# The closing products with W_t: from two fp32 matmuls a tile to three fp32r passes over high and low parts

## The chip, the cores and the metric

The kernel runs on all 8 cores of one Trainium2 chip. Each core computes 1024 of the 8192 output rows and exchanges nothing with the others. The metric is the device time of one launch in microseconds (us), that of the slowest core.

## The reference

One graph attention layer, a residual and a layer norm. `x` is 8192x256, `adj` is 8192x8192 (int32, 0 or 1, symmetric, diagonal set), `W` is 256x256, `a1` and `a2` have 256 elements.

```python
h = x @ W.T
src = h @ a1
dst = h @ a2
e = leaky_relu(src[:, None] + dst[None, :], negative_slope=0.2)
e = where(adj == 0, -9e15, e)
h_prime = softmax(e, axis=1) @ h
out = layernorm(x + h_prime, axis=-1)
```

Since `softmax(e) @ h` is `(softmax(e) @ x) @ W.T`, the kernel sums up the weighted rows of `x` over all 8192 nodes first and multiplies by `W.T` (called W_t) once, at the end. That last product is what the change is about.

## The kernel before, in words

**The loop.** A core walks over 64 blocks of 128 nodes. For each block b VectorE makes the unnormalised weights `w` (128 nodes x 1024 rows, L562) and adds `w` times the node's factor to the row sums (`sum_ps`, L596). TensorE adds the product of the block's `x` (turned: 256 features) and `w` to `acc`, which lies in PSUM as 2 halves of the core's rows x 2 halves of the features x 512. Of four blocks three are done in three fp32r passes (`pe_pass`, L741): ScalarE rounds `w` to `w_hi` (L486), GpSimd subtracts, `w_lo = w - w_hi` (L405), `x` is split in the same way, and TensorE forms x_hi w_hi, x_lo w_hi and x_hi w_lo. The other blocks (`WHOLE`, L59, block 63 among them) are done with one fp32 matmul for each piece (`pe_whole_block`, L755); the trace shows each fp32 matmul as two records, each fp32r matmul as one.

**The end of the loop.** TensorE does the last block's first half of rows (h=0), then turns the row sums with 8 small fp32 matmuls (L805), then does the second half (h=1), and then the closing products (`pe_products`, L777 to L791, first for h=0 and then for h=1). ScalarE copies `row_sum_parts` (L497), loads the table for the square root, copies half 0 of `acc` into `y` as soon as TensorE has ended it (L504), and half 1 in the same way.

**The closing products.** A half has 4 tiles of 128 rows. A tile's product is `y` (128 features x 128 rows, the weights that are loaded) times W_t (128 features x 256, the streamed operand), over two halves of the features: 2 fp32 matmuls. The products go to four places in two tensors of PSUM, `sum_ps` and `row_ps`; a tile of half 1 waits until the tile four before it has been read.

**The epilogue on the other engines.** Tiles 0 and 2 are divided by their row sums on ScalarE (L523) and added to the residual `res` on GpSimd (L414); the other six are done by VectorE in one instruction each (L641). Then VectorE takes the statistics of pairs of tiles (L669, L672), ScalarE the square root (L511), VectorE the reciprocal and the offset (L626, L628), ScalarE normalises (L529), for the last pair VectorE does (L632), and SyncE sends out each pair (L352). Before the first tile VectorE also reads the turned row sums (L647) and makes a few small tests on them, which end with a maximum at L659. The tests decide whether a second, general round runs; it doesn't with these inputs.

**What sets the order.** Each engine's list of instructions is written by hand and run in that order, and engines wait on counting semaphores (`wait_ge`). So what matters of an inserted instruction is where it stands in its engine's list: `vec_epilogue` (L644) for VectorE, `act_round` (L496 to L516) for ScalarE, `pool_residual` (L410) for GpSimd, `pe_round` (L793) and `pe_products` for TensorE. All transfers here are issued by SyncE.

Of the kernel before, what the change touches and what calls it, by code (L numbers as in the profile page):

```python
# [30 lines left out]
F32 = mybir.dt.float32  # L31
F32R = mybir.dt.float32r
I32 = mybir.dt.int32
U32 = mybir.dt.uint32
ALU = mybir.AluOpType
# [4 lines left out]
P = 128  # L40
N = 8192
F = 256
FK = F // P
# [4 lines left out]
HALVES = 2  # L48
# [51 lines left out]
def gat_kernel(nc, x, adj, x_rows, x_rows_t, W_a, W_t, out):  # L100
# [4 lines left out]
    with ExitStack() as ctx:  # L105
        def sb(name, shape, dt=F32):
            return ctx.enter_context(nc.sbuf_tensor(name, shape, dt))

        def sem(name):
            return ctx.enter_context(nc.semaphore(name))  # L110
# [3 lines left out]
        w = sb("w", [P, RING, ROWS])  # L114
# [8 lines left out]
        node_v = sb("node_v", [P, BLOCKS])  # L123
        w_a = sb("w_a", [P, FK, F + 2])
        w_t = sb("w_t", [P, FK, F])
        src_vec = sb("src_vec", [P, FK, 2])
        dst_vec = sb("dst_vec", [P, F])
        rows_t = sb("rows_t", [P, FK, ROWS])
# [21 lines left out]
        turned_sums = sum_ps[:, ROWS - 2 * TILES:ROWS].rearrange("p (t c) -> p t c", c=2)  # L150
        count = acc[:, 0, 1, 0:2]

        y = w[:, 0:HALVES, :].rearrange("p h (k n) -> p h k n", k=FK)

        def product_ps(t):

# [30 lines left out]
        sums_copied = sem("sums_copied")  # L187
        sums_turned = sem("sums_turned")
        sums_read = sem("sums_read")
        y_ready = sem("y_ready")  # L190
        product_ready = sem("product_ready")
        product_act = sem("product_act")
        product_vec = sem("product_vec")
# [214 lines left out]
                    pool_x_lo(pool, r, X_HI_AT[b])  # L408

        def pool_residual(pool, r):  # L410
            pool.wait_ge(res_loaded, 16 * (r + 1))
            for t in ACT_TILES:
                wait_product_used(pool, r, t)
                nc.gpsimd.tensor_tensor(res[:, t, :], res[:, t, :], divided[:, ACT_TILES.index(t), :],  # L414
                                        ALU.add).then_inc(res_pool, 1)
# [57 lines left out]
        def act_round(act, r):  # L473
            if r == 1:
                act_scale_x(act, 1, 0)
                act_x_hi(act, 1, 0)
                act_scale_x(act, 1, 1)
            for b in range(BLOCKS):
                if r == 1:
                    act.wait_ge(arg_ready, b + 1)  # L480
                    nc.scalar.activation(w[:, b % RING, :], w[:, b % RING, :], ACT.Exp).then_inc(exp_ready, 1)
                if b not in WHOLE:
                    act.wait_ge(w_ready, r * BLOCKS + b + 1)
                    if made_before(r, b, RING) > 0:
                        act.wait_ge(block_done, made_before(r, b, RING))
                    nc.scalar.copy(w_hi[:, b % RING, :], w[:, b % RING, :]).then_inc(hi_ready, 1)  # L486

                if b in SCALE_AT:
                    act_scale_x(act, r, SCALE_AT[b])
                if b in X_HI_AT:  # L490
                    act_x_hi(act, r, X_HI_AT[b])
                if r == 0:
                    for m, part in DOTS_AT.get(b, ()):
                        act_dst(act, m, part)

            act.wait_ge(summed, (r + 1) * BLOCKS)  # L496
            nc.scalar.copy(row_sum_parts[:, :], sum_ps[:, :]).then_inc(sums_copied, 1)  # L497
            nc.scalar.preload_act_table(ACT.Sqrt)
            for h in range(HALVES):
                if h == 0:  # L500
                    act.wait_ge(half_done, r + 1)
                else:
                    act.wait_ge(block_done, (r + 1) * BLOCKS)
                nc.scalar.copy(y[:, h, :, :], acc[:, h, :, :]).then_inc(y_ready, 1)  # L504
            act.wait_ge(row_sum_ready, r + 1)
            act_divide(act, r, 0)
            act_divide(act, r, 1)
            for g in range(NORMS):
                act.wait_ge(var_ready, r * NORMS + g + 1)
                part = norm_tiles(g)  # L510
                nc.scalar.activation(std[:, 0, part], mean_var[:, part, 1], ACT.Sqrt,  # L511
                                     bias=eps[:, 0:1]).then_inc(std_ready, 1)
                if g + 1 < NORMS:
                    act_normalise(act, r, g)
                if g + 2 < NORMS:
                    act_divide(act, r, g + 2)  # L516
# [119 lines left out]
        def vec_residual(dve, r, g):  # L636

            for t in range(TILES)[norm_tiles(g)]:
                if t in VEC_TILES:
                    dve.wait_ge(product_ready, r * TILES + t + 1)  # L640
                    nc.vector.scalar_tensor_tensor(res[:, t, :], product_ps(t), row_sum[:, 1, t:t + 1],  # L641
                                                   res[:, t, :], ALU.mult, ALU.add).then_inc(product_vec, 1)

        def vec_epilogue(dve, r, norm):  # L644
            dve.wait_ge(sums_turned, r + 1)

            nc.vector.tensor_scalar(row_sum[:, 0, :], turned_sums[:, :, 0], NO_SUM, None, ALU.max  # L647
                                    ).then_inc(sums_read, 1)
            dve.wait_ge(sums_read, r + 1)
            nc.vector.reciprocal(row_sum[:, 1, :], row_sum[:, 0, :]).then_inc(row_sum_ready, 1)  # L650
            dve.wait_ge(row_sum_ready, r + 1)
            if r == 0:

                norm(nc.vector.tensor_reduce(worst[:, 3:4], row_sum[:, 0, :], AX.X, ALU.min))
                for n, (bound, op) in enumerate(((Q_MOST, ALU.is_gt), (Q_LEAST, ALU.is_lt), (SAFE, ALU.is_gt),
                                                 (NO_SUM, ALU.is_le))):
                    last = nc.vector.tensor_scalar(found[:, n:n + 1], worst[:, n:n + 1], bound, None, op)
                norm(last)
                nc.vector.reduce_max(found[:, 4:5], found[:, 0:4], AX.X).then_inc(worst_ready, 1)  # L659
            dve.wait_ge(res_loaded, 16 * (r + 1))  # L660
            vec_residual(dve, r, 0)
            for g in range(NORMS):
                tiles = range(TILES)[norm_tiles(g)]
                for t in tiles:
                    if t in ACT_TILES:
                        dve.wait_ge(res_pool, r * len(ACT_TILES) + ACT_TILES.index(t) + 1)
                    else:
                        wait_product_used(dve, r, t)
                    last = nc.vector.bn_stats(bn[:, t, :], res[:, t, :])  # L669
                norm(last)  # L670
                for t in tiles:
                    last = nc.vector.bn_aggr(mean_var[:, t, :], bn[:, t, :])  # L672
                last.then_inc(var_ready, 1)

                if g + 1 < NORMS:
                    vec_residual(dve, r, g + 1)
                vec_finish(dve, r, g, norm)
            if r == 0:
                dve.wait_ge(worst_counted, 1)
                nc.vector.tensor_scalar(unsafe[:, :], count[:, 0:1], 0.0, None, ALU.is_gt).then_inc(flag_ready, 1)  # L680
# [95 lines left out]

        def pe_products(pe, r, h):  # L777

            pe.wait_ge(y_ready, r * HALVES + h + 1)
            for t in range(h * HALF_TILES, (h + 1) * HALF_TILES):  # L780
                if h >= 1:
                    wait_product_used(pe, r, t - HALF_TILES)
                elif t == 1 and r == 0:
                    pe.wait_ge(row_q_tested, 1)
                elif t == HALF_TILES - 1:
                    pe.wait_ge(sums_read, r + 1)
                at = slice((t % HALF_TILES) * P, (t % HALF_TILES + 1) * P)
                for k in range(FK):
                    last = nc.tensor.matmul(product_ps(t), y[:, h, k, at], w_t[:, k, :], start=(k == 0),  # L789
                                            stop=(k == FK - 1))  # L790
                last.then_inc(product_ready, 1)  # L791

        def pe_round(pe, r):  # L793
            if r == 1:
                pe.wait_ge(y_ready, HALVES)
            for b in range(BLOCKS - TAIL):
                pe_block(pe, r, b, range(HALVES)).then_inc(block_done, 1)

            for b in range(BLOCKS - TAIL, BLOCKS):
                last = pe_block(pe, r, b, (0,))  # L800
            last.then_inc(half_done, 1)

            pe.wait_ge(sums_copied, r + 1)
            for t in range(TILES):
                last = nc.tensor.matmul(turned_sums[:, t, :], row_sum_parts[:, t * P:(t + 1) * P],  # L805
                                        ones[:, 0:2], start=True, stop=True)
            last.then_inc(sums_turned, 1)
            for b in range(BLOCKS - TAIL, BLOCKS):
                pe_block(pe, r, b, (1,)).then_inc(block_done, 1)
            if r == 0:  # L810
                pe.wait_ge(w_t_loaded, 16)
            pe_products(pe, r, 0)
            pe_products(pe, r, 1)
            if r == 0:

                pe.wait_ge(worst_ready, 1)
                nc.tensor.matmul(count, ones[:, :], found[:, 4:5].to_broadcast([P, 2]),
                                 start=True, stop=True).then_inc(worst_counted, 1)
# [56 lines left out]
```

## Time and profile before

Three runs took 226.76 to 227.41 us, with a median of 227.37 us. The profiled execution took 226.62 us; the span of its slowest core, from the first to the last instruction, is 224.8 us (the eight cores: 223.4 to 224.8 us). All rows are those of this core.

| engine | busy us | share of the span | instructions |
|---|---|---|---|
| TensorE, matmul (PE) | 208.9 | 93% | 772 |
| TensorE, weight load (PEld) | 144.4 | 64% | 772 |
| VectorE (DVE) | 185.9 | 83% | 196 |
| ScalarE (ACT) | 128.5 | 57% | 304 |
| GpSimd (POOL) | 140.6 | 63% | 69 |

Times in rows are us from the start of the span; "L789" is line 789 of the kernel before. Busy shares are means over the whole span; the change touches only the last 20 us or so, and there the shares are others: the loop's last VectorE work ends before 203 us, and from then on TensorE works beside copies and small instructions. Records of matmuls overlap (they are pipelined), so the cost of one in a row of many is the distance between starts, not its duration.

### The profile page before, as it was taken

To read this page: it belongs to the slowest core of one execution; us is meant where nothing else is said; L and a number is where in the kernel's file an instruction comes from. 1 tells how busy PE (TensorE), PEld (TensorE's weight loads), DVE (VectorE), ACT (ScalarE), POOL (GpSimd) and SP (SyncE) were. 2 spreads that over 40 slices of the span, in tenths; PEclk is the share of its full clock that TensorE was granted. 3 is DMA by queue.
4 is the path that set the end of the run, shared out by engine and by line. 5 is a ranking of instruction groups with operands and counts; after the bars stand their busy time and mean duration, and the time that the engine had idled before them with its cause. 6 is when DMAs were issued, how large, how long until landed. Compare 5 with 4: busy or idle time off the path is not lost.

```text
span 224.8 us, 2637 instructions; the slowest of 8 cores (223.4 to 224.8 us)
## 1 busy us (share of the span) xinstructions
PE 208.9 (93%) x772; PEld 144.4 (64%) x772; DVE 185.9 (83%) x196; ACT 128.5 (57%) x304; POOL 140.6 (63%) x69
## 2 busy tenths in 40 slices
PE   8498979999999999999999999999999999999950
PEld 6144346476767676777767676858585858587740
DVE  0238999798989898989898989898989999790581
ACT  2332869575766666666666666666666672341360
POOL 0034157787878787868787787878696989900200
PEclk9979999999999999999999999999999999999985
DMA  6999999999989899485746996846575700000023
GB/s 163 178 325 331 346 335 352 312 347 335 313 290 300 275 271 279 157 202 176 203 170 187 264 311 208 208 150 206 160 212 148 225 17 0 3 0 0 0 93 102
DMA packets 13891, 45.83 MB, mean 204 GB/s; under 512 B 1328, under 2 KB 3888, under 8 KB 12976
## 3 DMA queue, kind: packets, MB, share of 16 engines
q1 hardware_dynamic: 13872, 45.62, 66.7%
q8 instruction: 7, 0.11, 0.2%
q14 instruction: 12, 0.10, 0.1%
HBM read 44.57 MB, written 1.05 MB: 203 GB/s over the span
## 4 chain that ended last, share of the span: by engine, by line
PE 77%; DMA 7%; SPq 4%; DVE 4%; POOL 3%; issue 2%; ACT 1%; POOLq 0%; DVEq 0%
PE acc L741 52%; PE acc L755 23%; DMA adj_sb<-adj 7%; POOL w_lo L405 3%; SPq L346 2%; SPq L342 2%; DVE res L641 1%; PE sum_ps L789 1%; PE row_ps L789 1%; PE sum_ps L805 1%; DVE bn L669 1%; DVE sum_ps L596 1%; ACT res L529 0%; DVE x_work L294 0%; SPq L359 0%
## 5 line engine op out<-in xcount | busy, mean ns | idle before, releaser
L405 POOL TENSOR_TENSOR w_lo<-w,w_hi 128x1024 fp32r<-128x1024 f32 x46 | 109.8, 2397 | 37.9 <-ACT w_hi L486 26.9
L562 DVE SCALAR_TENSOR_TENSOR w<-row_ps,node_q,adj_sb 128x1024 f32<-128x1024 f32 x63 | 80.5, 1278 | 2.4 <-PE acc L755 1.5
L486 ACT CAST w_hi<-w 128x1024 fp32r<-128x1024 f32 x46 | 48.3, 1051 | 59.7 <-DVE w L562 59.7
L596 DVE SCALAR_TENSOR_TENSOR sum_ps<-w,node_v,sum_ps 128x1024 f32<-128x1024 f32 x63 | 80.6, 1280 | 0.2
L755 PE MATMUL acc<-w,x_whole 128*128 128x512 f32 x144 | 65.1, 593 | 0.3 <-ACT x_whole L464 0.3
L741 PE MATMUL acc<-w_hi,x_hi 128*128 128x512 f32 x184 | 55.3, 422 | 1.3 <-ACT w_hi L486 1.3
L741 PE MATMUL acc<-w_lo,x_hi 128*128 128x512 f32 x184 | 49.8, 392 | 1.4 <-POOL w_lo L405 1.4
L741 PE MATMUL acc<-w_hi,x_lo 128*128 128x512 f32 x184 | 49.2, 389 | 0.0
L755 PEld LDWEIGHTS acc<-w,x_whole 128*128 128x128 f32 x144 | 27.1, 190 | 28.7 <-issue 25.4
L741 PEld LDWEIGHTS acc<-w_hi,x_hi 128*128 128x128 f32 x184 | 34.3, 188 | 15.9 <-issue 10.0
L741 PEld LDWEIGHTS acc<-w_lo,x_hi 128*128 128x128 f32 x184 | 34.2, 188 | 10.3 <-POOL w_lo L405 3.4
L741 PEld LDWEIGHTS acc<-w_hi,x_lo 128*128 128x128 f32 x184 | 34.5, 188 | 7.3
L301 POOL TENSOR_TENSOR x_lo<-x_work,x_hi 128x768 fp32r<-128x768 f32 (+1 forms) x16 | 28.5, 1780 | 5.9 <-ACT x_hi L471 5.9
L442 ACT ACTIVATE x_work<-x_work 128x256 f32<-128x256 f32 x64 | 26.0, 407 | 7.7 <-DVE x_work L294 7.7
L294 DVE TENSOR_TENSOR x_work<-x_sb,dst_vec 128x1024 f32<-128x1024 f32 (+1 forms) x16 | 19.8, 1240 | 11.7 <-POOL x_lo L301 9.6
L464 ACT ACTIVATE x_work<-x_sb,node_v 128x256 f32<-128x256 f32 x45 | 19.5, 497 | 0.0
L471 ACT CAST x_hi<-x_work 128x768 fp32r<-128x768 f32 (+1 forms) x16 | 12.9, 804 | 0.2
L442 ACT ACTIVATION_READ_ACCUMULATOR x_work<-x_work 128x1 f32 x64 | 12.0, 187 | 0.0
L414 POOL TENSOR_TENSOR res<-res,divided 128x256 f32<-128x256 f32 x2 | 1.5, 726 | 14.8 <-ACT divided L523 14.8
L294 POOL TENSOR_TENSOR x_work<-x_sb,dst_vec 128x512 f32<-128x512 f32 x1 | 1.3, 1265 | 13.8 <-DMA x_sb<-x 13.8
L734 PE MATMUL row_ps<-rows_t,src_vec 128*128 128x512 f32 x8 | 5.4, 810 | 3.7 <-DMA rows_t<-x_rows_t 3.7
L464 ACT ACTIVATE x_whole<-x_sb,node_v 128x256 f32<-128x256 f32 x15 | 7.4, 493 | 0.0
(55 smaller groups left out, 68.3 us busy)
## 6 DMA issues: line engine op xcount, KB each, us to landing
adj_sb<-adj SPq DMA_DIRECT2D x64, 512.0 KB, 6.2
x_sb<-x SPq DMA_DIRECT2D x7, 1024.0 KB, 13.7
rows_t<-x_rows_t SPq DMA_DIRECT2D x2, 512.0 KB, 7.0
res<-x_rows SPq DMA_DIRECT2D x1, 1024.0 KB, 12.2
out<-res SPq DMA_DIRECT2D x4, 256.0 KB, 2.2
x_sb<-x SPq DMA_DIRECT2D x2, 256.0 KB, 8.8
x_sb<-x SPq DMA_DIRECT2D x1, 512.0 KB, 11.6
w_a<-W_a SPq DMA_DIRECT2D x1, 258.0 KB, 2.7
```

The costliest lines, as they stand in the source:

```text
L294: ops.tensor_tensor(work(m), x_blocks(m), dst_vec[:, :].unsqueeze(1).broadcast_to([P, len(batch(m)), F]), ALU.mult).then_inc(made, 1)
L301: nc.gpsimd.tensor_tensor(x_place(x_lo, m), part_work(m), x_place(x_hi, m).bitcast(F32), ALU.subtract).then_inc(x_lo_ready, 1)
L405: nc.gpsimd.tensor_tensor(w_lo[:, b % RING, :], w[:, b % RING, :], w_hi[:, b % RING, :].bitcast(F32), ALU.subtract).then_inc(lo_ready, 1)
L442: last = nc.scalar.activation(work(m)[:, k, :], work(m)[:, k, :], ACT.Copy, accum_out=dst[:, b:b + 1])
L464: last = nc.scalar.activation(to, x_sb[:, b, :], ACT.Copy, scale=node_v[:, b:b + 1])
L471: nc.scalar.copy(x_place(x_hi, m), part_work(m)).then_inc(x_hi_ready, 1)
L486: nc.scalar.copy(w_hi[:, b % RING, :], w[:, b % RING, :]).then_inc(hi_ready, 1)
L562: nc.vector.scalar_tensor_tensor(w[:, b % RING, :], row_ps[:, :], node_q[:, b:b + 1], adj_block(b).bitcast(U32), ALU.max, ALU.min).then_in ...
L596: made = nc.vector.scalar_tensor_tensor(sum_ps[:, :], w[:, b % RING, :], v, sum_ps[:, :], ALU.mult, ALU.add)
L734: last = nc.tensor.matmul(row_ps[:, at], src_vec[:, k, 0:1].to_broadcast([P, P]), rows_t[:, k, at], start=(k == 0), stop=(k == FK - 1))
L741: last = nc.tensor.matmul(acc[:, h, f, :], x_part[:, b % X_RING, f * P:(f + 1) * P], w_part[:, b % RING, h * BANK:(h + 1) * BANK], start=F ...
L755: last = nc.tensor.matmul(acc[:, h, f, :], x_whole[:, WHOLE.index(b) % WHOLE_SLOTS, f * P:(f + 1) * P], w[:, b % RING, h * BANK:(h + 1) * ...
```

## The change

`y` is no longer stored as one fp32 array over `w`, but as `y_hi` (fp32r, over two slots of `w_hi`) and `y_lo` (fp32r, over two slots of `w_lo`). ScalarE's copy of a half of `acc` now writes `y_hi`, and a new VectorE instruction for each half subtracts, `y_lo = acc - y_hi`. W_t is split once: ScalarE rounds it to `w_t_hi` ahead of its copy of the row sums, GpSimd makes `w_t_lo = w_t - w_t_hi` after its last `w_lo`. Each tile's product is now 6 fp32r matmuls (y_hi w_t_hi, y_hi w_t_lo, y_lo w_t_hi, each over two halves of the features) in place of 2 fp32 ones. TensorE's products wait for `y_lo` in place of `y`, and for `w_t_lo` in place of the load of W_t.

```diff
@@ -123,6 +123,8 @@
         node_v = sb("node_v", [P, BLOCKS])
         w_a = sb("w_a", [P, FK, F + 2])
         w_t = sb("w_t", [P, FK, F])
+        w_t_hi = sb("w_t_hi", [P, FK, F], F32R)
+        w_t_lo = sb("w_t_lo", [P, FK, F], F32R)
         src_vec = sb("src_vec", [P, FK, 2])
         dst_vec = sb("dst_vec", [P, F])
         rows_t = sb("rows_t", [P, FK, ROWS])
@@ -150,7 +152,8 @@
         turned_sums = sum_ps[:, ROWS - 2 * TILES:ROWS].rearrange("p (t c) -> p t c", c=2)
         count = acc[:, 0, 1, 0:2]
 
-        y = w[:, 0:HALVES, :].rearrange("p h (k n) -> p h k n", k=FK)
+        y_hi = w_hi[:, 0:HALVES, :].rearrange("p h (k n) -> p h k n", k=FK)
+        y_lo = w_lo[:, 0:HALVES, :].rearrange("p h (k n) -> p h k n", k=FK)
 
         def product_ps(t):
 
@@ -187,7 +190,10 @@
         sums_copied = sem("sums_copied")
         sums_turned = sem("sums_turned")
         sums_read = sem("sums_read")
-        y_ready = sem("y_ready")
+        y_hi_ready = sem("y_hi_ready")
+        y_lo_ready = sem("y_lo_ready")
+        w_t_hi_ready = sem("w_t_hi_ready")
+        w_t_lo_ready = sem("w_t_lo_ready")
         product_ready = sem("product_ready")
         product_act = sem("product_act")
         product_vec = sem("product_vec")
@@ -408,6 +414,10 @@
                     pool_x_lo(pool, r, X_HI_AT[b])
 
         def pool_residual(pool, r):
+            if r == 0:
+                pool.wait_ge(w_t_hi_ready, 1)
+                nc.gpsimd.tensor_tensor(w_t_lo[:, :, :], w_t[:, :, :], w_t_hi[:, :, :].bitcast(F32),
+                                        ALU.subtract).then_inc(w_t_lo_ready, 1)
             pool.wait_ge(res_loaded, 16 * (r + 1))
             for t in ACT_TILES:
                 wait_product_used(pool, r, t)
@@ -493,6 +503,9 @@
                     for m, part in DOTS_AT.get(b, ()):
                         act_dst(act, m, part)
 
+            if r == 0:
+                act.wait_ge(w_t_loaded, 16)
+                nc.scalar.copy(w_t_hi[:, :, :], w_t[:, :, :]).then_inc(w_t_hi_ready, 1)
             act.wait_ge(summed, (r + 1) * BLOCKS)
             nc.scalar.copy(row_sum_parts[:, :], sum_ps[:, :]).then_inc(sums_copied, 1)
             nc.scalar.preload_act_table(ACT.Sqrt)
@@ -501,7 +514,7 @@
                     act.wait_ge(half_done, r + 1)
                 else:
                     act.wait_ge(block_done, (r + 1) * BLOCKS)
-                nc.scalar.copy(y[:, h, :, :], acc[:, h, :, :]).then_inc(y_ready, 1)
+                nc.scalar.copy(y_hi[:, h, :, :], acc[:, h, :, :]).then_inc(y_hi_ready, 1)
             act.wait_ge(row_sum_ready, r + 1)
             act_divide(act, r, 0)
             act_divide(act, r, 1)
@@ -641,7 +654,14 @@
                     nc.vector.scalar_tensor_tensor(res[:, t, :], product_ps(t), row_sum[:, 1, t:t + 1],
                                                    res[:, t, :], ALU.mult, ALU.add).then_inc(product_vec, 1)
 
+        def vec_y_lo(dve, r, h):
+
+            dve.wait_ge(y_hi_ready, r * HALVES + h + 1)
+            nc.vector.tensor_tensor(y_lo[:, h, :, :], acc[:, h, :, :], y_hi[:, h, :, :].bitcast(F32),
+                                    ALU.subtract).then_inc(y_lo_ready, 1)
+
         def vec_epilogue(dve, r, norm):
+            vec_y_lo(dve, r, 0)
             dve.wait_ge(sums_turned, r + 1)
 
             nc.vector.tensor_scalar(row_sum[:, 0, :], turned_sums[:, :, 0], NO_SUM, None, ALU.max
@@ -657,6 +677,7 @@
                     last = nc.vector.tensor_scalar(found[:, n:n + 1], worst[:, n:n + 1], bound, None, op)
                 norm(last)
                 nc.vector.reduce_max(found[:, 4:5], found[:, 0:4], AX.X).then_inc(worst_ready, 1)
+            vec_y_lo(dve, r, 1)
             dve.wait_ge(res_loaded, 16 * (r + 1))
             vec_residual(dve, r, 0)
             for g in range(NORMS):
@@ -776,7 +797,7 @@
 
         def pe_products(pe, r, h):
 
-            pe.wait_ge(y_ready, r * HALVES + h + 1)
+            pe.wait_ge(y_lo_ready, r * HALVES + h + 1)
             for t in range(h * HALF_TILES, (h + 1) * HALF_TILES):
                 if h >= 1:
                     wait_product_used(pe, r, t - HALF_TILES)
@@ -785,14 +806,15 @@
                 elif t == HALF_TILES - 1:
                     pe.wait_ge(sums_read, r + 1)
                 at = slice((t % HALF_TILES) * P, (t % HALF_TILES + 1) * P)
-                for k in range(FK):
-                    last = nc.tensor.matmul(product_ps(t), y[:, h, k, at], w_t[:, k, :], start=(k == 0),
-                                            stop=(k == FK - 1))
+                for n, (y_part, w_t_part) in enumerate(((y_hi, w_t_hi), (y_hi, w_t_lo), (y_lo, w_t_hi))):
+                    for k in range(FK):
+                        last = nc.tensor.matmul(product_ps(t), y_part[:, h, k, at], w_t_part[:, k, :],
+                                                start=(n == 0 and k == 0), stop=(n == 2 and k == FK - 1))
                 last.then_inc(product_ready, 1)
 
         def pe_round(pe, r):
             if r == 1:
-                pe.wait_ge(y_ready, HALVES)
+                pe.wait_ge(y_lo_ready, HALVES)
             for b in range(BLOCKS - TAIL):
                 pe_block(pe, r, b, range(HALVES)).then_inc(block_done, 1)
 
@@ -808,7 +830,7 @@
             for b in range(BLOCKS - TAIL, BLOCKS):
                 pe_block(pe, r, b, (1,)).then_inc(block_done, 1)
             if r == 0:
-                pe.wait_ge(w_t_loaded, 16)
+                pe.wait_ge(w_t_lo_ready, 1)
             pe_products(pe, r, 0)
             pe_products(pe, r, 1)
             if r == 0:
```

## Rows read from the trace of the kernel before

**Rows 1.** The chain of waits that ended last: start us, us, what; x is records.

```profile
195.95 8.17 PE acc L741 x36
204.12 1.72 PE acc L755 x4
205.84 1.68 PE sum_ps L805 x16
207.51 1.82 PE acc L755 x4
209.34 0.86 PE sum_ps L789 x4
210.20 1.73 PE row_ps L789 x8
211.93 0.88 PE sum_ps L789 x4
212.83 0.48 DVE res L641
...
219.07 0.73 DVE res L632 x2
```

**Rows 2.** Timeline of ScalarE: start us, us, engine, line, operation; in brackets idle before.

```profile
200.06 1.01 ACT L497 COPY row_sum_parts<-sum_ps 128x1024 f32<-128x1024 f32 x1 [5.55 <-DVE sum_ps L596]
205.87 1.01 ACT L504 COPY w<-acc 128x1024 f32<-128x1024 f32 x1 [3.50 <-PE acc L755]
209.38 1.01 ACT L504 COPY w<-acc 128x1024 f32<-128x1024 f32 x1 [2.49 <-PE acc L755]
210.30 0.47 ACT L523 ACTIVATE divided<-sum_ps,row_sum 128x256 f32<-128x256 f32 x1
```

**Rows 3.** Timeline of VectorE, from the loop's last weights to the last residual.

```profile
196.15 1.28 DVE L562 SCALAR_TENSOR_TENSOR w<-row_ps,node_q,adj_sb 128x1024 f32<-128x1024 f32 x1 [1.52 <-PE acc L755]
197.35 2.67 DVE L596 SCALAR_TENSOR_TENSOR sum_ps<-w,node_v,sum_ps 128x1024 f32<-128x1024 f32 x2
...
207.63 0.17 DVE L647 TENSOR_SCALAR row_sum<-sum_ps 128x8 f32<-128x8 f32 x1 [5.23 <-PE sum_ps L805]
...
208.63 0.16 DVE L659 TENSOR_REDUCE found<-found 128x1 f32<-128x4 f32 x1
211.17 0.48 DVE L641 SCALAR_TENSOR_TENSOR res<-row_ps,row_sum,res 128x256 f32<-128x256 f32 x1 [2.38 <-PE row_ps L789]
...
212.46 0.25 DVE L672 BATCH_NORM_AGGREGATE mean_var<-bn 128x2 f32<-128x6 f32 x2
...
214.28 0.25 DVE L672 BATCH_NORM_AGGREGATE mean_var<-bn 128x2 f32<-128x6 f32 x2
214.44 0.45 DVE L641 SCALAR_TENSOR_TENSOR res<-sum_ps,row_sum,res 128x256 f32<-128x256 f32 x1
...
216.78 0.48 DVE L641 SCALAR_TENSOR_TENSOR res<-sum_ps,row_sum,res 128x256 f32<-128x256 f32 x1
```

**Rows 4.** Timeline of GpSimd and SyncE: last low part, first residual, load of W_t.

```profile
194.59 2.37 POOL L405 TENSOR_TENSOR w_lo<-w,w_hi 128x1024 fp32r<-128x1024 f32 x1
...
210.92 0.73 POOL L414 TENSOR_TENSOR res<-res,divided 128x256 f32<-128x256 f32 x1 [13.96 <-ACT divided L523]
...
122.11 0.43 SPq L373 DMA_DIRECT2D w_t<-W_t  x1
```

**Rows 5.** Timeline of TensorE: first weight load and last records of the products.

```profile
208.75 0.19 PEld L789 LDWEIGHTS sum_ps<-w_t,w 128*128 128x128 f32 x1 [0.24 <-issue]
...
215.39 1.22 PE L789 MATMUL sum_ps<-w_t,w 128*128 128x256 f32 x4
```

**Rows 6.** One window of TensorE: stretch, length, busy (records), granted clock, DMA share, GB/s.

```profile
214.50:215.00 0.50, 0.50 (x4) 0.81 0.00 0
```

**Rows 7.** Groups by shape, whole span: count, busy us, mean ns, idle before.

```profile
L604 DVE TENSOR_SCALAR x_whole<-x_sb,node_v 128x256 f32<-128x256 f32 x3 | 1.0, 347 | 1.5 <-ACT node_v L448 1.5
L294 POOL TENSOR_TENSOR x_work<-x_sb,dst_vec 128x512 f32<-128x512 f32 x1 | 1.3, 1265 | 13.8 <-DMA x_sb<-x 13.8
```

## The prediction

> **What bounds the kernel now.** Over the whole span the page puts TensorE first, but the change lies in the last 16 us, so I read the chain of waits there. It runs through TensorE without a gap: the loop's last fp32r passes, the last block in two halves with the turned row sums between them, then the products of tiles 0 to 3, until 212.81 [rows 1]. There it crosses to VectorE, which does the residual of tile 3 at 212.83, and never goes back to TensorE: from tile 4 on no product is on the chain, which stays with VectorE and ScalarE to the last normalisation at 219.07 [rows 1]. So of the eight products only the first four set the end, and the last tile's residual starts at 216.78 [rows 3] because VectorE has come to it. The timelines of VectorE, ScalarE and GpSimd then say where there is room: VectorE idles 5.23 us before 207.63 and 2.38 us before the first residual at 211.17 [rows 3], ScalarE 5.55 us before 200.06 [rows 2], GpSimd 13.96 us before 210.92 [rows 4].
>
> **Splitting W_t: hidden, 0.** ScalarE is free from 200.06 - 5.55 = 194.51; rounding 512 elements takes less than the 1.01 of a copy of 1024 [rows 2], so it ends before 195.6. The load that it waits for was issued at 122.11 [rows 4], over 70 us earlier. GpSimd ends its last low part at 194.59 + 2.37 = 196.96 [rows 4], and a subtract of 512 takes it 1.27 (its one two-operand instruction of that size, [rows 7]): done at 198.2. TensorE wants the parts for its first weight load of the products at 208.75 [rows 5]. The cover is 10 us; without it the two would cost up to 2.3 us. Queued behind them are ScalarE's copy at 200.06, whose result TensorE takes only after 205.84 [rows 1], and GpSimd's residual at 210.92.
>
> **Half 0 of y: hidden, 0.** ScalarE's copy runs from 205.87 to 206.88 as before [rows 2]; its output type changes, its size doesn't. The new subtract goes onto VectorE, which has nothing then. Subtract of 128x1024 with one operand in PSUM does not stand in the trace; the nearest rows are VectorE's two-tensor instructions of that size with an operand in PSUM, which take 1.28 and let the next one start 197.35 - 196.15 = 1.20 after [rows 3]. With 0.03 for the hand-over (a product ends at 212.81, its residual starts at 212.83, [rows 1]) it runs from 206.91 to 208.19, and TensorE's first weight load was at 208.75: 0.56 to spare. Behind it stand the row sums, at 208.11 instead of 207.63. They and the tests take 208.63 + 0.16 - 207.63 = 1.16 [rows 3], so VectorE is free at 209.27; ScalarE's first division at 210.30 [rows 2] needs only the first two of them.
>
> **Half 1 of y: on the path, +0.45 and then +0.24.** ScalarE's copy ends at 209.38 + 1.01 = 210.39 [rows 2]. The second subtract stands in VectorE's list ahead of the first residual. It starts at 210.42, and the residual of tile 1 can start 1.20 later, at 211.62 instead of 211.17 [rows 3]. Part of that is given back, because before VectorE still had to wait for the product of tile 3. Counted from the residual of tile 1, the first pair's last step starts 212.46 - 211.17 = 1.29 later, and a residual follows such a step after 214.44 - 214.28 = 0.16 where it waits for nothing [rows 3]. So VectorE would have been ready for tile 3 at 212.62 and started it at 212.83: 0.21 of waiting. After the change it is ready at 211.62 + 1.45 = 213.07, which is 0.24 later than before. Everything after that hangs on VectorE and moves with it.
>
> **The products: shorter, off the path.** Records of TensorE now, by the chain [rows 1]: an fp32r pass of 512 columns 8.17 / 36 = 0.227; an fp32 record of 512 columns 1.72 / 4 = 0.43; an fp32 record of 256 columns 1.73 / 8 = 0.216; a weight load with only 2 columns streamed 1.68 / 16 = 0.105. The products take 32 x 0.216 = 6.9 us. An fp32r pass of 256 columns does not stand in the trace. Bounds: 0.105 below (no load was quicker), 0.227 above (twice the columns). An fp32 record takes time in proportion to its columns (0.43 and 0.216), so streaming 512 columns once is half of 0.43 = 0.215; the fp32r pass adds 0.012 to that. For 256 columns I take 0.108 + 0.012 = 0.12, near the lower end, because the load of the next weights evidently lies beside the streaming in the loop. 48 x 0.12 = 5.8 us: 1.1 us less work on TensorE. Its start is still set by the last block, at 209.34 [rows 1]. Tile 1 is then done at 209.34 + 12 x 0.12 = 210.78, tile 3 at 212.22, tile 7 at 215.10. VectorE wants them at 211.62, 213.07 and 216.78 + 0.24 = 217.02, so all of the gain is waiting time. Half 1 of the products waits for the second subtract, until 211.73, which is before tile 3 is done. From the deadlines, a pass of up to (213.07 - 209.34) / 24 = 0.155 costs nothing; even at the granted clock of 0.81 that the last products had [rows 6], 0.12 / 0.81 = 0.148 stays below. Tile 2 goes by ScalarE (0.47, [rows 2]) and GpSimd (0.73, [rows 4]): 211.50 + 1.2 = 212.70, ahead of the residual of tile 3.
>
> On the overlap the loop's row speaks: load and stream one after the other would be 0.105 + 0.215 = 0.32, and the pass took 0.227 [rows 1]. The Trainium skill (TensorE: Matmul & The Clock Gate, "What overlaps and what doesn't") says that weight loads overlap matmuls in flight only where the row group differs, which all these full-height matmuls don't; by that rule the first rival below would be the outcome. The trace disagrees with it for 512 columns; for 256 no row here shows it.
>
> **Sum.** 0 + 0 + 0.24 + 0 = +0.24 us on the profiled execution, 226.62 to 226.86, its span 224.8 to 225.0. That execution lay 0.75 under the median of the runs, 227.37; on the median it is 227.61, or 227.6.
>
> **Bounds of the subtract.** Above: GpSimd needs 2.37 for the same subtract [rows 4]. Below: VectorE does a one-tensor operation of 256 elements in 0.35 [rows 7] and a two-tensor one in 0.48 [rows 3], so a quicker way exists for some; I let it go down to half, 0.60. I take 1.20, the row with the same engine, size and place of one operand. The Trainium skill (VectorE: DVE Perf Modes, "Why PSUM operands drop a tier") has it that an fp32 operand in PSUM allows the plain rate only; the 1.28 of the rows with PSUM agrees, and by it the lower bound falls away.
>
> **The rivals.**
> *TensorE becomes the bound (slower).* If a load can't hide behind 256 columns, a pass costs 0.105 + 0.114 = 0.219 and tile 7 is done at 209.34 + 48 x 0.219 = 219.85, where its residual now starts at 216.78: +3.1 us, 230.4 on the median (at 0.227, 230.8). It decides from 0.155 a pass on, the place is the queue of TensorE from tile 3. For it: load (0.105) and half a stream (0.108) are so near each other that neither covers the other with room. Against it: the loop's 0.227. 11%.
> *The pass isn't one (the change doesn't do what it says).* If at 256 columns an fp32r product costs what an fp32 product costs now, 2 x 0.216, then 48 x 0.432 = 20.7, tile 7 at 230.1, +13.3 us, 240.7. For it: nothing but that no 256-column pass is in the trace; against it: one record for each pass in the loop. 3%.
> *The subtract is slow.* With 2.37 the first residual starts at 212.79, tile 3 at 214.24: +1.41, 228.8. Writing the rounded type is in the trace on ScalarE and GpSimd, not on VectorE. 6%.
> *The subtract is quick.* With 0.60 the first residual starts at 211.02, tile 3 at 212.47, after its product at 212.22: -0.36, 227.0. 6%.
>
> **How the numbers follow.** The forecast has 74%, its own range is 227.0 to 228.2. About 0.3%, 0.68 us, is what a measurement of this kernel can tell from no change. Of the 74% I put 65 within 0.3% (+0.24 is a third of it), 5 above (several hand-overs late at once), 4 below (work outside the epilogue falling otherwise). The quick subtract adds 5 within and 1 below; the three slow rivals add 20 above. Faster 5%, same 70%, slower 25%. The range, 226.8 to 229.0, takes in the forecast and both ends of the subtract and leaves out the two TensorE rivals.
>
> **What would show it.** Right: 48 records of the products about 0.12 apart, the last ended near 215; two new VectorE instructions of about 1.28 us, the second starting at ScalarE's end; the residual of tile 1 about 0.45 later and of tile 3 about 0.24 later against the last block's end; the chain crossing ScalarE and VectorE (copy, subtract, residual) and no product in it. Wrong: a chain that still runs through L789's successors, VectorE idle ahead of residuals of tiles 3 to 7, or a subtract far from 1.28.

## The result: the epilogue went nearly as worked out, and 1.4 us came from outside it

The changed kernel takes 228.38 us (median of 7 runs, 227.61 to 229.42), the kernel before, measured beside it, 226.76 us (7 runs, 226.28 to 227.41). The ratio is 1.0069, 95% interval 1.0050 to 1.0088: slower, by more than the 0.3% that counts as no change. The prediction's likeliest case was +0.24 us, no change to be seen. Its range (226.8 to 229.0) held the time, but for none of the reasons that it gave, and that is luck: it was counted from the earlier median of 227.37, and from there the measured 228.38 - 226.76 = 1.62 would have come to 228.99, its very end.

The profiled execution took 227.61 us. Its slowest core has a span of 224.6 us, which is 0.2 less than before. So the first thing to read is not in the rows at all: 227.61 - 224.6 = 3.0 us lie outside the longest span, where before 226.62 - 224.8 = 1.8 did.

| runs | time outside the longest span of a core, us: lowest, median, highest | longest span, median |
|---|---|---|
| before (31, of the first series of experiments) | 1.75, 1.83, 1.94 | 225.0 |
| changed (7) | 3.01, 3.23, 3.42 | 225.3 |

The two stretches of values are apart by more than 1 us: 1.40 of the 1.6 us are outside the spans.

**The epilogue in the profile after.** The timelines of ScalarE, VectorE, GpSimd and TensorE in the changed kernel (start us, us, engine, line, operation; in brackets idle before):

```profile
193.88 0.61 ACT L508 CAST w_t_hi<-w_t 128x512 fp32r<-128x512 f32 x1
196.38 1.30 POOL L419 TENSOR_TENSOR w_t_lo<-w_t,w_t_hi 128x512 fp32r<-128x512 f32 x1
...
206.43 1.22 DVE L660 TENSOR_TENSOR w_lo<-acc,w_hi 128x1024 fp32r<-128x1024 f32 x1 [4.58 <-ACT w_hi L517]
...
208.19 0.19 PEld L811 LDWEIGHTS sum_ps<-w_t_hi,w_hi 128*128 128x128 f32 x1 [0.24 <-issue]
...
208.82 1.01 ACT L517 CAST w_hi<-acc 128x1024 fp32r<-128x1024 f32 x1 [2.49 <-PE acc L776]
...
209.32 0.40 PE L811 MATMUL row_ps<-w_t_hi,w_hi 128*128 128x256 f32 x2
...
209.87 1.23 DVE L660 TENSOR_TENSOR w_lo<-acc,w_hi 128x1024 fp32r<-128x1024 f32 x1 [1.14 <-ACT w_hi L517]
...
210.02 0.40 PE L811 MATMUL row_ps<-w_t_hi,w_hi 128*128 128x256 f32 x2
...
210.35 0.74 POOL L424 TENSOR_TENSOR res<-res,divided 128x256 f32<-128x256 f32 x1 [12.67 <-ACT divided L536]
...
211.01 0.48 DVE L654 SCALAR_TENSOR_TENSOR res<-row_ps,row_sum,res 128x256 f32<-128x256 f32 x1
...
211.40 0.74 DVE L690 BATCH_NORM_STATS2 bn<-res 128x6 f32<-128x256 f32 x2
...
212.18 0.25 DVE L693 BATCH_NORM_AGGREGATE mean_var<-bn 128x2 f32<-128x6 f32 x2
...
212.34 0.45 DVE L654 SCALAR_TENSOR_TENSOR res<-sum_ps,row_sum,res 128x256 f32<-128x256 f32 x1
...
212.46 0.30 ACT L524 ACTIVATE std<-mean_var,eps 128x2 f32<-128x2 f32 x1 [1.07 <-DVE mean_var L693]
...
212.79 0.17 DVE L639 RECIPROCAL std<-std 128x2 f32<-128x2 f32 x1
...
213.99 0.40 PE L811 MATMUL sum_ps<-w_t_hi,w_lo 128*128 128x256 f32 x2
...
216.35 0.47 DVE L654 SCALAR_TENSOR_TENSOR res<-sum_ps,row_sum,res 128x256 f32<-128x256 f32 x1
```

Both parts of W_t are ready at 197.7, ten microseconds ahead of TensorE's first load at 208.19. The first subtract ends at 207.65, 0.54 ahead of it. Two tiles that follow each other start 0.70 apart with six passes each (209.32, 210.02): 0.117 a pass. The last product ends at 214.4, two microseconds before VectorE takes it at 216.35. And the chain of waits, from the last block on, has no product in it ("issue" is time in which the engine waited for nothing that the profile shows):

```profile
206.96 1.84 PE acc L776 x4
208.80 0.02 issue
208.82 1.02 ACT w_hi L517
209.84 0.02 issue
209.87 0.38 DVE w_lo L660
210.25 0.76 issue
211.01 0.48 DVE res L654
...
218.64 0.73 DVE res L645 x2
```

As a yardstick that doesn't depend on where the loop ends, I take the stretch from the start of ScalarE's copy of half 1 to the end of VectorE's last normalisation. Before: 219.07 + 0.73 - 209.38 = 10.42 [rows 1, 2]. After: 218.64 + 0.73 - 208.82 = 10.55. On all eight cores it lies within 0.02 of 10.43 before and of 10.56 after. So the change costs the epilogue 0.12 to 0.13 us.

### The profile page after: what moved, and what is told of

The parts are those of the page before. It is cut to its first block, busy times and chain, and to the rows that moved or that the text cites. A ratio compares the mean times of both kernels' runs of the same rounds, so it can differ in the third digit from the quotient of the medians.

```text
span 224.2 us, 2673 instructions; the slowest of 8 cores (222.5 to 224.6 us)
## 1 busy us (share of the span) xinstructions
PE 209.1 (93%) x788; PEld 144.8 (65%) x788; DVE 188.3 (84%) x198; ACT 129.1 (58%) x305; POOL 141.9 (63%) x70
## 4 chain that ended last, share of the span: by engine, by line
PE 75%; DVE 6%; DMA 5%; issue 4%; POOL 3%; SPq 2%; ACT 1%; DVEq 0%; POOLq 0%
PE acc L762 52%; PE acc L776 23%; DMA adj_sb<-adj 5%; POOL w_lo L411 3%; DVE x_work L300 2%; SPq L352 1%; DVE res L654 1%; DVE bn L690 1%; PE sum_ps L827 1%; DVE sum_ps L609 1%; DVE sum_ps L606 1%; SPq L348 1%; ACT res L542 0%; ACT w_hi L517 0%; SPq L365 0%
## 5 line engine op out<-in xcount | busy, mean ns | idle before, releaser
L660 DVE TENSOR_TENSOR w_lo<-acc,w_hi 128x1024 fp32r<-128x1024 f32 x2 | 2.5, 1226 | 5.7 <-ACT w_hi L517 5.7
```

The costliest lines, as they stand in the source:

```text
L660: nc.vector.tensor_tensor(y_lo[:, h, :, :], acc[:, h, :, :], y_hi[:, h, :, :].bitcast(F32), ALU.subtract).then_inc(y_lo_ready, 1)
```

## The experiments

**Where do the 1.4 us come from?** Three theories: A, the length of TensorE's list of instructions, which grew from 3203 to 3267 as built (two rounds, of which the general one never runs); B, the executed epilogue; C, the three semaphores more.

`b_dead64`, the kernel before with

```diff
             pe_products(pe, r, 1)
+            if r == 1:
+                for _ in range(16):
+                    nc.tensor.matmul(count, ones[:, :], found[:, 4:5].to_broadcast([P, 2]), start=True, stop=True)
```

> The kernel before, with 16 fp32 matmuls added at the end of TensorE's list in the general round, which does not run: no instruction more is executed, and TensorE's stream grows from 3203 to 3267 instructions, the length that it has in the changed kernel. Theory A (the 1.3 us that the changed kernel takes outside the cores' spans come from the length of TensorE's stream, that is from where its end lies): slower by 1.0 to 1.6 us, ratio 1.005 to 1.007, span as before. Theory B (they come from the executed epilogue: subtracts, waits, passes): ratio 1.000. Theory C (from the three semaphores more): ratio 1.000.

Measured: 228.30 us, ratio 1.0078 (1.0046 to 1.0110), with the longest span at a median of 224.9 and 3.03 to 3.49 us outside it (9 runs). Nothing of the change is in this kernel, and nothing more is executed; it has the whole loss. That speaks for theory A.

`b_sems`, the kernel before with

```diff
+        spare = [sem(f"spare{n}") for n in range(3)]
```

> The kernel before with three semaphores more that nothing uses (79 instead of 76, as in the changed kernel). Theory C (time outside the spans grows with the semaphores): slower by 1.0 to 1.6 us, ratio 1.005 to 1.007. Theories A and B: ratio 1.000.

Measured: ratio 1.0002 (0.9985 to 1.0019), 1.76 to 1.95 us outside the longest span. Theory C falls.

`a_short`, the changed kernel with

```diff
                 for n, (y_part, w_t_part) in enumerate(((y_hi, w_t_hi), (y_hi, w_t_lo), (y_lo, w_t_hi))):
+                    if r == 1 and n > 0:
+                        continue
...
-                                                start=(n == 0 and k == 0), stop=(n == 2 and k == FK - 1))
+                                                start=(n == 0 and k == 0), stop=(n == (0 if r == 1 else 2) and k == FK - 1))
```

> The changed kernel, in which the general round's products keep the first pass only; that round does not run, so every executed instruction is the same, and TensorE's stream has 3203 instructions, as before the change. Theory A (length of TensorE's stream): the 1.3 us outside the spans go, what is left is the epilogue's own +0.1 to +0.3 us: ratio to before 1.000 to 1.002. Theory B (executed epilogue) and theory C (semaphores): ratio 1.007 as for the changed kernel.

Measured: 226.68 us, ratio 0.9997 (0.9978 to 1.0016), 1.75 to 1.95 us outside. Every executed instruction of the change is there, and the loss is gone. Theory B falls.

`a_dead64`, the changed kernel with the same 16 matmuls as `b_dead64`:

> The changed kernel with 16 fp32 matmuls added at the end of the general round, which does not run: TensorE's stream has 3331 instructions, 128 more than before the change. Theory A in the form that only the place of the stream's end within a block of 128 instructions (the 8 KB of one fetch) counts: as with 3203, ratio 1.000 to 1.002. Theory A in the form that every 64 instructions cost 1.3 us: ratio 1.012. Theories B and C: 1.007.

Measured: 226.72 us, ratio 0.9997 (0.9982 to 1.0012), 1.74 to 1.92 us outside. A longer list is cheaper than that of the changed kernel, so what counts is not its length. The place where it ends is left, and the next four kernels look for it.

**Which places?** Four kernels like `b_dead64` with 8, 24, 48 and 80 matmuls (4 instructions each), one execution each; the time outside the longest span is steady enough for that (see the table above).

> The kernel before with 8 fp32 matmuls more in the general round, which does not run: TensorE's stream has 3235 instructions. Read: the time of the run less the longest span of a core, which was 1.8 us for streams of 3203 and 3331 and 3.2 to 3.3 for 3267. If the end of the stream has to lie within a certain stretch for the cost, this run and the next give where the stretch begins and ends: 1.8 if it begins after 3235, 3.2 if before. Theory of a cost by length: 2.5.

> As the run before it with 24 matmuls more, 3299 instructions. 1.8 us outside the longest span if the stretch has ended before 3299, 3.2 if it has not.

> 48 matmuls more, 3395 instructions, which is 128 more than the 3267 that cost 1.4 us. If the stretch comes back every 128 instructions (8 KB), 3.2 us outside the longest span; if every 256 (the 16 KB of the packets that the trace shows at the end on the queue of TensorE's instructions), 1.8.

> 80 matmuls more, 3523 instructions, 256 more than 3267. 3.2 us outside the longest span if the stretch comes back every 256 or every 128 instructions; 1.8 if it was one place alone.

| TensorE's instructions | above a multiple of 256 | outside the longest span, us |
|---|---|---|
| 3203 (before, `a_short`) | 131 | 1.8 |
| 3235 (`b_dead32`) | 163 | 1.76 |
| 3267 (changed, `b_dead64`) | 195 | 3.2, 3.3 |
| 3299 (`b_dead96`) | 227 | 1.84 |
| 3331 (`a_dead64`) | 3 | 1.8 |
| 3395 (`b_dead192`) | 67 | 1.85 |
| 3523 (`b_dead320`) | 195 | 3.35 |

The costly stretch around 3267 lies between 3235 and 3299 and is thus shorter than 64 instructions. It is not back after 128 (3395), and it is back after 256 (3523). The page of the profile before shows in what pieces code comes (queue, kind: packets, MB, share):

```profile
q8 instruction: 7, 0.11, 0.2%
q14 instruction: 12, 0.10, 0.1%
```

On queue 8, 0.11 MB in 7 packets are 16 KB each, 256 instructions of 64 bytes; the changed kernel has the same line. The packets of queue 14 have 8 KB, the size that the expectation of `a_dead64` took. I take queue 8 for TensorE's: 7 times 256 instructions are more than any other engine executes here (772 matmuls and 772 weight loads, against 304 on ScalarE). The Trainium skill (Runtime: NRT & Kernel Launch, "Instruction fetch mechanics") says that an engine's instruction memory is refilled in blocks of 16 KiB, 256 instructions. The recurrence after 256 agrees with that, and so do the packets of queue 8; those of queue 14 don't. That the time goes to a fetch at the program's exit is my reading of it. What is shown is the dependence on the place of the end alone. The instructions in the trace end with the span, its DMA packets a little later: one more 16 KB packet of queue 8 starts 0.03 to 0.92 us behind the span, on every core of the cheap kernels and of the costly ones alike (only in `a_early`, below, it comes 1.5 us ahead of the end, and the time outside is 1.75 to 1.95 us all the same). So this packet alone is not the difference, and which step waits stays open.

**What sets the end of the epilogue?** Theory V, VectorE's list; theory P, the products on TensorE. The four kernels from here on end TensorE's list at 3331, where the exit is cheap. `a_sub2`, the changed kernel with the second subtract done twice (`sub_step` is a new semaphore):

```diff
...
+            dve.wait_ge(y_hi_ready, r * HALVES + 2)
+            nc.vector.tensor_tensor(y_lo[:, 1, :, :], acc[:, 1, :, :], y_hi[:, 1, :, :].bitcast(F32),
+                                    ALU.subtract).then_inc(sub_step, 1)
+            dve.wait_ge(sub_step, r + 1)
             vec_y_lo(dve, r, 1)
```

> The changed kernel with the second subtract of y done twice on VectorE (and dead instructions in the general round, TensorE's stream 3331 long, where the exit costs nothing). Theory V (VectorE's list sets the end of the epilogue, as predicted): one subtract of 1.2 us more ahead of the first residual moves everything behind it: +1.2 us against the same kernel with one subtract, ratio to before 1.004 to 1.006. Theory P (the products on TensorE set the end): nothing, 1.000.

Measured: 228.38 us, ratio 1.0061 (1.0038 to 1.0085). Its chain of waits:

```profile
210.21 1.02 ACT w_hi L518
211.23 0.02 issue
211.26 1.24 DVE w_lo L682
...
213.66 0.47 DVE res L655
...
221.29 0.73 DVE res L646 x2
```

The yardstick is 221.29 + 0.73 - 210.21 = 11.81: the whole second subtract, 1.26, arrives at the end. That speaks for theory V, but not by itself: the second half's products wait for the same subtract, so theory P would not have given the "nothing" of the expectation either. The chain has no product in it, though, and the next kernel loads TensorE alone.

`a_four`, the changed kernel with a fourth pass:

```diff
-                for n, (y_part, w_t_part) in enumerate(((y_hi, w_t_hi), (y_hi, w_t_lo), (y_lo, w_t_hi))):
+                for n, (y_part, w_t_part) in enumerate(((y_hi, w_t_hi), (y_hi, w_t_lo), (y_lo, w_t_hi), (y_lo, w_t_lo))):
...
-                                                start=(n == 0 and k == 0), stop=(n == 2 and k == FK - 1))
+                                                start=(n == 0 and k == 0), stop=(n == 3 and k == FK - 1))
```

> The changed kernel with a fourth pass (low part of y times low part of W_t): 64 fp32r matmuls in place of 48, TensorE's stream 3331 long. With 0.117 us a pass the products of tile 3 come at 208.8 + 32 x 0.117 = 212.54, of tile 7 at 216.3, where VectorE wanted them at 212.34 and 216.35 in the profile of the changed kernel. Theory V (VectorE sets the end): +0.0 to +0.3 us, ratio 0.999 to 1.002. Theory P (TensorE sets it, 16 passes more): +1.9 us, ratio 1.008.

Measured: 226.97 us, ratio 1.0013 (0.9996 to 1.0031). ScalarE's copy in its timeline, and its chain:

```profile
209.16 1.01 ACT L517 CAST w_hi<-acc 128x1024 fp32r<-128x1024 f32 x1 [2.49 <-PE acc L776]
```

```profile
209.12 0.93 PE sum_ps L811 x8
210.06 1.87 PE row_ps L811 x16
211.92 0.95 PE sum_ps L811 x8
212.87 0.03 issue
212.90 0.48 DVE res L654
...
219.14 0.73 DVE res L645 x2
```

The chain has gone back to the products of tiles 0 to 3 and leaves them at tile 3, as before the change, but the yardstick is 219.14 + 0.73 - 209.16 = 10.71, only 0.16 longer. 1.87 / 16 = 0.117 a pass; a tile of eight takes 0.94. The residual of tile 3 starts 212.90 - 209.16 = 3.74 after ScalarE's copy, where it was 212.34 - 208.82 = 3.52 in the changed kernel: VectorE now waits 0.2 for TensorE. So the three passes left room for somewhat less than a third more work on TensorE, and of theory P's +1.9 us only 0.16 came: theory V.

**Two attempts at a faster version.** `a_early`: after the epilogue each engine reads the flag and jumps over the general round; in the changed kernel 5.2 us pass between VectorE's last normalisation and the end of the span (219.37 to 224.6). Here the flag is made and read earlier:

```diff
+        flags = []
...
+                if r == 0 and g == NORMS - 1:
+                    dve.wait_ge(flag_ready, 1)
+                    flags.append(dve.value_load(unsafe[0:1, 0:1], min_val=0, max_val=1))
                 if g + 1 < NORMS:
                     vec_residual(dve, r, g + 1)
                 vec_finish(dve, r, g, norm)
-            if r == 0:
-                dve.wait_ge(worst_counted, 1)
-                nc.vector.tensor_scalar(unsafe[:, :], count[:, 0:1], 0.0, None, ALU.is_gt).then_inc(flag_ready, 1)
+                if r == 0 and g == NORMS - 2:
+                    dve.wait_ge(worst_counted, 1)
+                    nc.vector.tensor_scalar(unsafe[:, :], count[:, 0:1], 0.0, None, ALU.is_gt).then_inc(flag_ready, 1)
...
-            dve.wait_ge(flag_ready, 1)
-            flag = dve.value_load(unsafe[0:1, 0:1], min_val=0, max_val=1)
-            with dve.If(flag > 0):
+            with dve.If(flags[0] > 0):
```

> The changed kernel (stream 3331 long) with the test for the general round made earlier: VectorE writes the flag after the third pair's offset and reads it while it waits for the last square root, in place of after its last instruction. Theory F (after the epilogue each engine reads the flag, jumps over the general round and must fetch code, and the last of these sets the end of the span): VectorE's jump comes 0.7 us earlier, the others 1 us or more: -0.5 to -0.9 us, ratio to before 0.996 to 0.998. Theory S (SyncE's wait for the last write sets the end): no change, 1.000.

Measured: 227.33 us, ratio 1.0031 (1.0012 to 1.0049): slower, against both theories. Two things went wrong. VectorE's read of the flag did not fit into the wait for the square root: the last reciprocal has 0.67 of idle time ahead of it, where it was 0.40, and the write of the flag takes 0.07 of the chain as well. ScalarE's copy started at 208.44, so the yardstick is 218.59 + 0.74 - 208.44 = 10.89, 0.33 longer:

```profile
208.44 1.01 ACT L519 CAST w_hi<-acc 128x1024 fp32r<-128x1024 f32 x1 [2.49 <-PE acc L779]
...
218.39 0.17 DVE L641 RECIPROCAL std<-std 128x2 f32<-128x2 f32 x1 [0.67 <-ACT std L526]
218.59 0.74 DVE L647 TENSOR_SCALAR res<-res,mean_var,std 128x256 f32<-128x256 f32 x2
```

And the jumps did come earlier, with VectorE, ScalarE and TensorE at their barriers by 222.6 in place of 224.3 (slowest cores of the two kernels), but now their code was fetched while the last output was being written. The issues of DMAs (KB each, us to landing), `a_early`:

```profile
out<-res SPq DMA_DIRECT2D x4, 256.0 KB, 3.1
```

and `a_dead64`:

```profile
out<-res SPq DMA_DIRECT2D x4, 256.0 KB, 2.5
```

On the eight cores this median lies between 2.6 and 3.1 in `a_early` and between 2.2 and 2.6 in `a_dead64`. The writes land later, and SyncE, which waits for the last of them, reached its barrier at 224.4 as the last engine, where it had been 1.4 us ahead of the last one in the changed kernel (222.9 of 224.3). That the fetches slow the writes fits these times; it was not tested by itself.

`a_tiles`, the changed kernel with two residuals taken off VectorE:

```diff
-ACT_TILES = (0, 2)
+ACT_TILES = (0, 2, 4, 6)
...
+                if g + 2 < NORMS:
+                    act_divide(act, r, g + 2)
                 if g + 1 < NORMS:
                     act_normalise(act, r, g)
-                if g + 2 < NORMS:
-                    act_divide(act, r, g + 2)
```

> The changed kernel (stream 3331 long) with tiles 4 and 6 divided on ScalarE and added on GpSimd like tiles 0 and 2, each division ahead of the normalisation that it stood behind. VectorE does four residuals in place of six. Theory V (VectorE's list sets the end of the epilogue): 0.38 us less in each of the last two pairs' stretches, less what ScalarE's list, then nearly full, holds back: -0.3 to -0.7 us, ratio to before 0.996 to 0.999. Theory P (the products on TensorE set it) or ScalarE at once in VectorE's place: 1.000 or above.

Measured: 226.91 us, ratio 0.9994 (0.9974 to 1.0013): nothing that can be measured. In its chain of waits the gain is there:

```profile
210.16 1.02 ACT w_hi L517
...
214.52 1.10 ACT res L542 x2
215.62 0.19 ACT std L524
...
216.23 1.09 ACT res L542 x2
...
217.94 1.09 ACT res L542 x2
...
219.45 0.73 DVE res L645 x2
```

219.45 + 0.73 - 210.16 = 10.02, 0.53 less than in the changed kernel and 0.40 less than before; the steps of a pair are now 1.71 apart (214.52, 216.23, 217.94), and the chain runs through ScalarE's normalisations, three in place of one. But the time is that of the slowest of eight cores, and where the loop ends differs from core to core far more: ScalarE's copy of half 1 starts between 206.6 and 210.2 us on the eight cores of this one execution.

## Why the prediction was right and wrong, by its steps

- *W_t hidden*: right, with 10 us of room.
- *Half 0 hidden*: right, 0.54 of room against 0.56 worked out. The subtract, which had no row before, took 1.22 and 1.23, and let the next instruction start 1.14 after; 1.28 and 1.20 had been taken.
- *Half 1, +0.45 at the first residual*: from ScalarE's copy to that residual it was 211.17 - 209.38 = 1.79 [rows 2, 3] and is 211.01 - 208.82 = 2.19: +0.40. Right.
- *+0.24 at tile 3 and behind it*: 212.83 - 209.38 = 3.45 [rows 2, 3] became 212.34 - 208.82 = 3.52: +0.07, and +0.13 at the end, as VectorE's reciprocal now waits until 212.76 for ScalarE's square root (212.46 + 0.30), 0.06 more. The term that was mis-sized is the 1.29 from the first residual to the end of the pair's step, taken as VectorE's own work. It held a wait: before, the statistics could not start until GpSimd had added tile 0, at 210.92 + 0.73 = 211.65 [rows 4]. Now GpSimd is done at 211.09, ahead of VectorE, and the same step takes 212.18 - 211.01 = 1.17. So 0.12 us of what I took for VectorE's own work was waiting for GpSimd, and could be given back.
- *Products 0.12 a pass, off the path*: right, 0.117. The point from which TensorE decides came a little earlier than the 0.155 worked out: in `a_four`, products that start at 209.12 and a VectorE that would be ready at 209.16 + 3.52 = 212.68 leave 3.56 / 24 = 0.148 a pass. The first rival, load and stream one after the other at 0.219, is refuted. By that the trace disagrees, for full-height passes of 256 columns too, with the rule of the Trainium skill (TensorE: Matmul & The Clock Gate, "What overlaps and what doesn't") that weight loads overlap only where the row group differs. The rivals on the subtract fall as well.
- *The sum*: this is the step that failed. "The sum is made on the profiled execution, 226.62", with what lies around its span, 1.8 us, taken along as a constant. I had counted every instruction that is executed and where it waits, but not that the lists themselves grow, in both rounds, and that the exit has a price which depends on where TensorE's list ends. That price went from 1.83 to 3.23 us. With the list ended elsewhere the change measures 0.9997 (0.9982 to 1.0012), which is the "no change" that the sum of the epilogue had given.

So the case forecast at 74% came about in the epilogue, but its time did not (228.38 lies above its own range, which ended at 228.2), and the 25% for "slower" were given to mechanisms that did not occur.

## What to carry to other kernels

Compare the time of a run with the longest span of its cores first: if two kernels differ there, no timeline explains it, and padding a round that never runs tells in one execution whether the place where the code ends is the cause. In an epilogue, find the engine whose list sets the end: 1.3 us taken off TensorE (6.9 - 48 x 0.117) were worth nothing here, and one more instruction of 1.2 us in VectorE's list cost all of its time where it hid behind no wait. Before one engine's wait is subtracted from a step, look for a second wait under it.

## What was not expected of the hardware

- A launch costs 1.4 us more (3.23 against 1.83 us outside the longest span) when TensorE's list ends at 3267 instructions, and again at 3523, 256 further, but not at 3203, 3235, 3299, 3331 or 3395. Other places were not tried.
- Jumping over unused code earlier did not end the span earlier: with it the median landing of the output writes, 2.2 to 2.6 us on the eight cores of `a_dead64`, became 2.6 to 3.1 us.
